# A graph attention kernel: order of the moves and the store, nine added products, weight passes

## The chip, the cores and the metric

The kernel runs on one core of one Trainium2 chip. The metric is the device time in microseconds (us); less is better. A core has these engines: TensorE multiplies matrices into PSUM banks (PE in the profile, its weight loads PEld), VectorE (DVE), ScalarE (ACT) and GpSimd (POOL) work on elements, SyncE (SP) issues the DMAs of this kernel. They run side by side and wait for each other only by semaphores, each of them in the order of its own list of instructions.

## The reference

For each of B = 32 graphs with L = 512 nodes and D = 512 features, and an integer adjacency matrix:

```python
Q = x @ Wq; K = x @ Wk; V = x @ Wv
sc = einsum('bld,bmd->blm', Q, K) / sqrt(D)
sc = where(adj == 0, -inf, sc)            # rows with no neighbour: all 0
w = softmax(sc)
y = x + einsum('blm,bmd->bld', w, V) @ Wo + bo
out = (y - mean) / sqrt(var + 1e-5) * gamma + beta
```

All of it is float32.

## The kernel before, in words

**Products.** Each float32 operand is split into a high part (`_hi`, rounded for TensorE, by ScalarE) and a low part (`_lo`, what is left, by VectorE). A product of two operands is three products, high by high, high by low and low by high, summed in one PSUM bank. All are 128 x 128 weights by 128 x 512 columns. Two weight products are made first, m_qk from Wq and Wk and m_vo from Wv and Wo (48 TensorE products each, L263 to L273); their loop goes over four row blocks c of the raw weights, waits for both low parts of the block, and goes over four banks d. After that a graph needs 192 products in four groups of 48: queries (x by m_qk), scores (queries by x), values (x by m_vo), attend (p_t by values). m_qk uses the banks `near`, m_vo the banks `far`.

**Order on TensorE.** queries and values of graph 0, then for each graph b: scores(b), queries(b+1), attend(b), values(b+1) (L277 to L281). At the end it is scores(31), values(31), attend(31).

**The way of the probabilities.** VectorE adds the mask to the scores and takes the row extremes (L412), ScalarE takes exponentials (L310), VectorE transposes within 32 x 32 blocks into the tile `blocks` (L432). SP then moves pieces with 16 DMAs (`move_blocks`, L158 to L163), each of 32 rows of 513 floats from `blocks` to `p_t[1]`, four for each of four tiles; the 513th float carries the row sums. ScalarE makes the high part (`high_pt`, L327), VectorE the low part in place (`low_pt`, L435), and attend waits for the tile's low part (L254). `inverse_sums` (L439) needs all four tiles; `output` (L449) and `moments` (L417, L420) follow on VectorE, tile by tile. ScalarE (L316) and GpSimd (L560, L563) finish the layer norm of a graph; for the last graph VectorE does the most of it, tile by tile (L523 to L533), and the four tiles are stored one by one (L211 to L216).

**Order on SP.** It is written out by hand in `graph` (L174): load x for the next graph (after this graph's residual and the former graph's outputs), load x transposed for the graph after the next, store the former graph's output (`store`, L168: waits for the store before it and for GpSimd's four tiles, L171), move the pieces (waits for the four transposes, L159), load the next adjacency matrix (L156, after this graph's masks). Every instruction on SP stands behind the waits ahead of it. `inverse_sums` waits for the store of the graph two before (L445). For the last two graphs `ahead` is 1 and 0, and loads are left out.

**Order on VectorE around the end.** The mask of graph 31 (L399), the outputs of graph 30, the softmax of graph 31, three low parts of values, `low_pt` of tile 0, the fourth value, `low_pt` of tiles 1 to 3, the inverse sums and the four output tiles. ScalarE has the same order for the high parts.

`RUN_ROOM` (L29) is the length of a row of `blocks` and of `p_t[1]` in floats; 513 of them are moved.

Of the kernel before, what the change touches and what calls it, by code (L numbers as in the profile page):

```python
# [16 lines left out]
F32 = mybir.dt.float32  # L17
F32R = mybir.dt.float32r
# [4 lines left out]
P = 128  # L23
# [2 lines left out]
Q = 32  # L26
QUADS = P // Q
RUN = 512 + 1
RUN_ROOM = 512 + 32  # L29


def graph_attention(nc, xT, x, adj, wqT, wkT, wvT, wo, bo, gamma, beta, out):
    B, L, D = x.shape
    C = D // P
# [8 lines left out]
    with ExitStack() as ctx:  # L43
        def sb(name, shape, dt=F32):
            return ctx.enter_context(nc.sbuf_tensor(name, shape, dt))

        def sem(name):
            return ctx.enter_context(nc.semaphore(name))
# [10 lines left out]

        p_t = sb("p_t_hi", [P, R, L], F32R), sb("p_t_lo", [P, R, RUN_ROOM], F32R)  # L60
        x_t_raw = sb("x_t_raw", [P, C, L])
# [4 lines left out]

        blocks = sb("blocks", [P, QUADS, RUN_ROOM])
        resid = [sb(f"resid{k}", [P, R, D]) for k in range(2)]
# [14 lines left out]
        minus_one = sb("minus_one", [P, R])  # L83
        eps = sb("eps", [P, R])

        wait_slot = sb("wait_slot", [P, 2, R, 2])
        banks = [ctx.enter_context(nc.psum_tensor(f"bank{k}", [P, 512], F32)) for k in range(8)]


        w_loaded = [sem(f"w_loaded{k}") for k in range(2 * C)]  # L90
        ln_loaded = sem("ln_loaded")
        xt_loaded = sem("xt_loaded")
        adj_loaded = sem("adj_loaded")
        x_loaded = sem("x_loaded")
        w_hi = sem("w_hi")
        w_lo = sem("w_lo")
# [46 lines left out]
        near, far = banks[:4], banks[4:]  # L143
# [6 lines left out]
        @block.sync  # L150
        def _(sp):
            def load_xt(b):
                sp.dma_start(x_t_raw[:], xT[b]).then_inc(xt_loaded, 16)

            def load_adj(b):
                sp.dma_start(adj_raw[:], adj[b]).then_inc(adj_loaded, 16)  # L156

            def move_blocks(b):  # L158
                sp.wait_ge(blocks_ready, STEPS * b + STEPS)  # L159
                for a in range(QUADS):  # L160
                    for q in range(QUADS):
                        sp.dma_start(p_t[1][Q * q:Q * q + Q, a, :RUN].bitcast(F32),  # L162
                                     blocks[Q * a:Q * a + Q, q, :RUN]).then_inc(pt_moved[a], 16)  # L163

            def load_x(b, par):
                sp.dma_start(resid[par][:], x_rows[b]).then_inc(x_loaded, 16)

            def store(b, par, first=False):  # L168
                if not first:
                    sp.wait_ge(stored, 16 * b)  # L170
                sp.wait_ge(out_ready, STEPS * b + STEPS)  # L171
                sp.dma_start(out_rows[b], y[par][:]).then_inc(stored, 16)

            def graph(b, par, ahead=2, behind=True, second=False):  # L174
                if ahead >= 1:
                    sp.wait_ge(resid_ready, STEPS * b + STEPS)
                    if behind:
                        sp.wait_ge(y_ready, STEPS * b)
                    load_x(b + 1, 1 - par)
                if ahead >= 2:  # L180
                    sp.wait_ge(xt_lo, STEPS * b + 2 * STEPS)
                    load_xt(b + 2)
                if behind:
                    store(b - 1, 1 - par, first=second)
                move_blocks(b)
                if ahead >= 1:
                    sp.wait_ge(masked, STEPS * b + STEPS)
                    load_adj(b + 1)

            for k in range(2 * C):  # L190
                for w in (2 * (k // C), 2 * (k // C) + 1):
                    c = k % C
                    sp.dma_start(w_raw[w][:, c, :], w_src[w][P * c:P * c + P, :]).then_inc(w_loaded[k], 16)
            load_xt(0)
            for row, tile in ((gamma, gamma_bc), (beta, beta_bc), (bo, bo_bc)):
                sp.dma_start(tile[:], row.rearrange("(a d) -> a d", a=1).broadcast_to([P, D])).then_inc(ln_loaded, 16)
            load_adj(0)
            sp.wait_ge(xt_lo, STEPS)
            load_xt(1)
            sp.wait_ge(w_lo, 4 * C)  # L200
            load_x(0, 0)
            graph(0, 0, behind=False)
            graph(1, 1, second=True)
            with sp.Fori(2, B - 4, 2) as b:
                graph(b, 0)
                graph(b + 1, 1)
            graph(B - 4, 0)
            graph(B - 3, 1)
            graph(B - 2, 0, ahead=1)
            graph(B - 1, 1, ahead=0)  # L210
            for i in range(R):  # L211
                if i < R - 1:
                    sp.wait_ge(last_out, i + 1)
                else:
                    sp.wait_ge(last_chunk_out, 1)
                sp.dma_start(out_rows[B - 1][:, i, :], y[1][:, i, :]).then_inc(last_stored, 16)  # L216
            sp.wait_ge(stored, 16 * (B - 1))
            sp.wait_ge(last_stored, 16 * R)

        @block.tensor  # L220
        def _(pe):
# [9 lines left out]
            def cols(k):  # L231
                return slice(P * k, P * k + P)
# [18 lines left out]
            def attend(b, half, v_just_made=False):  # L251
                (p_hi, p_lo), (v_hi_part, v_lo_part) = p_t, v
                for i in range(R):
# [6 lines left out]
                        done = pe.matmul(half[i][:], p_lo[:, i, cols(j)], v_hi_part[:, j, :], start=False, stop=(j == R - 1))  # L260
                    done.then_inc(o_ps, 1)

            for k in range(2):  # L263
                (a_hi, a_lo), (b_hi, b_lo) = w_part[2 * k], w_part[2 * k + 1]
                for c in range(C):
                    pe.wait_ge(w_lo, 2 * (C * k + c + 1))
                    for d in range(C):
                        bank = (near, far)[k][d]
                        pe.matmul(bank[:], a_hi[:, c, cols(d)], b_hi[:, c, :], start=(c == 0), stop=False)  # L269
                        pe.matmul(bank[:], a_hi[:, c, cols(d)], b_lo[:, c, :], start=False, stop=False)  # L270
                        done = pe.matmul(bank[:], a_lo[:, c, cols(d)], b_hi[:, c, :], start=False, stop=(c == C - 1))  # L271
                        if c == C - 1:
                            done.then_inc(m_ps, 1)  # L273
            queries(0, 0, near, freed=(m_lo, C))
# [113 lines left out]
        def _(dve):  # L388
            def low(dst, src, high_part, signal):
                dve.tensor_tensor(dst, src, high_part.bitcast(F32), ALU.subtract).then_inc(signal, 1)  # L390
# [56 lines left out]
            def output(b, par, half, i):  # L447
                dve.wait_ge(o_ps, STEPS * b + i + 1)
                dve.scalar_tensor_tensor(y[par][:, i, :], half[i][:], row_inv[:, par, i:i + 1],  # L449
                                         resid[par][:, i, :], ALU.mult, ALU.add).then_inc(y_ready, 1)  # L450

            for k in range(2 * C):
                for w in (2 * (k // C), 2 * (k // C) + 1):
                    dve.wait_ge(w_hi, 2 * k + w % 2 + 1)
                    low(w_part[w][1][:, k % C, :D], w_raw[w][:, k % C, :], w_part[w][0][:, k % C, :], w_lo)
# [168 lines left out]
```

## Time and profile before

| | |
|---|---|
| Runs before (3) | median 1447.9 us, 1447.41 to 1448.49 |
| Profiled execution, its time | 1448.41 us |
| Span of the profiled execution | 1446.6 us |
| TensorE busy | 1422.2 us, 98% of the span, 6240 products |
| VectorE, ScalarE, GpSimd busy | 772.1, 494.6, 584.2 us |
| Mean granted TensorE clock | 0.996 |
| DMA | 173.09 MB, 36.8% of the 16 engines' span |

The span goes from the first instruction to the last that the profiler saw; the execution's own time is 1.81 us longer. Times in rows count from the start of the span. A row of the timeline has the start, the duration, the engine, the line, the operation, out<-in, the shape, and in brackets the idle time before it and what ended it. Products on TensorE overlap: a product is shown with 0.39 us, and the next starts 0.23 us after it.

### The profile page before, as it was taken

What the parts mean: (1) busy time and instruction counts of PE and PEld (TensorE: products, weight loads), DVE (VectorE), ACT (ScalarE), POOL (GpSimd) and SP (SyncE); (2) the same over time, 40 slices, a digit from 0 to 9 for tenths busy, and PEclk for the clock granted to TensorE, in tenths of its full rate; (3) what the DMA queues carried; (4) which work ended last, traced back from release to release, by engine and by line L of the source; (5) the groups of instructions that cost most, each with busy time, mean ns of one, the idle gap of its engine ahead of it and who ended that gap; (6) DMA issues with size and microseconds to landing.
All of it is one profiled execution on the core that took longest, in us unless ns stands there. A gap on an engine that the chain in (4) does not pass through costs nothing.

```text
span 1446.6 us, 17723 instructions
## 1 busy us (share of the span) xinstructions
PE 1422.2 (98%) x6240; PEld 1175.2 (81%) x6240; DVE 772.1 (53%) x1629; ACT 494.6 (34%) x920; POOL 584.2 (40%) x518
## 2 busy tenths in 40 slices
PE   8999999999999999999999999999999999999994
PEld 6888888888888888888888888888888888888883
DVE  5455554555554555554555544555545555545554
ACT  4333333333333333233333243333243333242331
POOL 1153335553335553345543345543345543345514
PEclk9999999999999999999999999999999999999998
DMA  6233424333433343433343333334343334343322
GB/s 254 75 129 117 145 88 129 116 132 116 131 101 120 122 136 116 120 112 115 124 136 119 110 123 112 124 126 131 98 134 109 123 118 143 90 142 102 102 59 88
DMA packets 70386, 173.09 MB, mean 120 GB/s; under 512 B 10592, under 2 KB 10592, under 8 KB 62176
## 3 DMA queue, kind: packets, MB, share of 16 engines
q1 hardware_dynamic: 70368, 172.86, 36.8%
q8 instruction: 10, 0.16, 0.0%
q14 instruction: 8, 0.07, 0.0%
HBM read 105.64 MB, written 33.55 MB: 96 GB/s over the span
## 4 chain that ended last, share of the span: by engine, by line
PE 94%; SPq 1%; DVE 1%; issue 1%; POOL 1%; DMA 1%; ACT 0%; POOLq 0%; DVEq 0%
PE bank L228 23%; PE bank L227 23%; PE bank L226 23%; PE bank L259 8%; PE bank L260 8%; PE bank L258 8%; SPq L162 1%; PE bank L269 1%; PE bank L270 1%; PE bank L271 1%; DMA adj_raw<-in_adj 0%; POOL y L560 0%; POOL y L563 0%; DVE y L449 0%; DVE stats L417 0%
## 5 line engine op out<-in xcount | busy, mean ns | idle before, releaser
L550 POOL TENSOR_TENSOR var_eps<-mean_var,eps 128x4 f32<-128x4 f32 x31 | 18.5, 598 | 763.8 <-DVE mean_var L420 763.8
L258 PE MATMUL bank<-v_hi,p_t_hi 128*128 128x512 f32 x512 | 200.1, 391 | 8.4 <-DVE p_t_lo L390 8.4
L260 PE MATMUL bank<-v_hi,p_t_lo 128*128 128x512 f32 x512 | 201.7, 394 | 0.0
L259 PE MATMUL bank<-v_lo,p_t_hi 128*128 128x512 f32 x512 | 201.5, 394 | 0.0
L316 ACT ACTIVATE y<-y,neg_mean_rstd,rstd 128x512 f32<-128x512 f32 x124 | 91.0, 805 | 317.3 <-POOL neg_mean_rstd L555 317.3
L226 PE MATMUL bank<-x_t_hi,m_qk_hi 128*128 128x512 f32 x512 | 199.2, 389 | 0.0
L227 PE MATMUL bank<-x_t_lo,m_qk_hi 128*128 128x512 f32 x512 | 199.2, 389 | 0.0
L228 PE MATMUL bank<-x_t_hi,m_qk_lo 128*128 128x512 f32 x512 | 199.2, 389 | 0.0
L226 PE MATMUL bank<-m_vo_hi,x_t_hi 128*128 128x512 f32 x512 | 199.2, 389 | 0.0
L227 PE MATMUL bank<-m_vo_lo,x_t_hi 128*128 128x512 f32 x512 | 199.2, 389 | 0.0
L226 PE MATMUL bank<-x_t_hi,q_t_hi 128*128 128x512 f32 x512 | 199.2, 389 | 0.0
L227 PE MATMUL bank<-x_t_lo,q_t_hi 128*128 128x512 f32 x512 | 199.2, 389 | 0.0
L228 PE MATMUL bank<-x_t_hi,q_t_lo 128*128 128x512 f32 x512 | 199.2, 389 | 0.0
L228 PE MATMUL bank<-m_vo_hi,x_t_lo 128*128 128x512 f32 x512 | 199.2, 389 | 0.0
L310 ACT ACTIVATE probs<-bank,neg_max 128x512 f32<-128x512 f32 x128 | 88.4, 690 | 285.5 <-DVE neg_max L412 285.5
L412 DVE CUSTOM_DVE_ANT_0 bank<-bank,adj_raw 128x512 f32<-128x512 f32 x128 | 89.0, 695 | 168.1 <-issue 168.1
L546 POOL TENSOR_TENSOR resid<-resid,bo_bc 128x512 f32<-128x512 f32 x128 | 162.5, 1306 | 36.0 <-DMA resid<-in_x 36.0
L560 POOL TENSOR_TENSOR y<-y,gamma_bc 128x512 f32<-128x512 f32 x124 | 156.6, 1297 | 35.7 <-ACT y L316 35.7
L390 DVE TENSOR_TENSOR q_t_lo<-bank,q_t_hi 128x512 fp32r<-128x512 f32 x128 | 88.3, 689 | 135.2 <-ACT q_t_hi L298 135.2
L390 DVE TENSOR_TENSOR v_lo<-bank,v_hi 128x512 fp32r<-128x512 f32 x128 | 82.8, 686 | 143.7 <-ACT v_hi L298 143.7
L563 POOL TENSOR_TENSOR y<-y,beta_bc 128x512 f32<-128x512 f32 x124 | 156.2, 1294 | 0.0
L390 DVE TENSOR_TENSOR p_t_lo<-p_t_lo,p_t_hi 128x512 fp32r<-128x512 f32 x128 | 88.6, 693 | 119.6 <-ACT p_t_hi L298 119.2
(67 smaller groups left out, 2125.0 us busy)
## 6 DMA issues: line engine op xcount, KB each, us to landing
p_t_lo<-blocks SPq DMA_DIRECT2D x512, 64.1 KB, 2.0
x_t_raw<-in_xT SPq DMA_DIRECT2D x32, 1024.0 KB, 4.8
adj_raw<-in_adj SPq DMA_DIRECT2D x32, 1024.0 KB, 5.0
resid<-in_x SPq DMA_DIRECT2D x32, 1024.0 KB, 5.3
out_y<-y SPq DMA_DIRECT2D x31, 1024.0 KB, 4.4
resid<-in_wqT SPq DMA_DIRECT2D x4, 256.0 KB, 3.8
resid<-in_wkT SPq DMA_DIRECT2D x4, 256.0 KB, 4.0
y<-in_wvT SPq DMA_DIRECT2D x4, 256.0 KB, 5.6
```

The lines of the kernel that those rows point to most:

```text
L226: pe.matmul(bank[:], a_hi[:, c, a_cols], b_hi[:, c, :], start=(c == 0), stop=False)
L227: pe.matmul(bank[:], a_hi[:, c, a_cols], b_lo[:, c, :], start=False, stop=False)
L228: last = pe.matmul(bank[:], a_lo[:, c, a_cols], b_hi[:, c, :], start=False, stop=(c == C - 1))
L258: pe.matmul(half[i][:], p_hi[:, i, cols(j)], v_hi_part[:, j, :], start=(j == 0), stop=False)
L259: pe.matmul(half[i][:], p_hi[:, i, cols(j)], v_lo_part[:, j, :], start=False, stop=False)
L260: done = pe.matmul(half[i][:], p_lo[:, i, cols(j)], v_hi_part[:, j, :], start=False, stop=(j == R - 1))
L316: act.activation(y[par][:, i, :], y[par][:, i, :], ACT.Identity, bias=neg_mean_rstd[:, par, i:i + 1], scale=rstd[:, par, i:i + 1]).then_in ...
L390: dve.tensor_tensor(dst, src, high_part.bitcast(F32), ALU.subtract).then_inc(signal, 1)
L412: dve.tensor_tensor_reduce(half[i][:], half[i][:], mask_add[:, i, :], -SCALE, 3.0e38, ALU.add, ALU.min, neg_max[:, par, i:i + 1]).then_inc ...
L546: pool.tensor_tensor(resid[par][:, i, :], resid[par][:, i, :], bo_bc[:], ALU.add).then_inc(resid_ready, 1)
L560: pool.tensor_tensor(y[par][:, i, :], y[par][:, i, :], gamma_bc[:], ALU.mult).then_inc(scaled, 1)
L563: pool.tensor_tensor(y[par][:, i, :], y[par][:, i, :], beta_bc[:], ALU.add).then_inc(out_ready, 1)
```

## The change

Four edits, in one diff. Rows of `blocks` and `p_t[1]` become 576 floats long instead of 544. In `graph` on SP the store of the former graph's output goes behind the moves and behind the adjacency load. A tile `warm` (128 x 512) is cleared by VectorE as its first instruction, and TensorE multiplies it by itself nine times into the banks `far` before the weight products; nothing reads these results, and the first real product of each of these banks starts the sum afresh. In the weight products each row block c now has three passes over the four banks: high by high after the high parts are there, low by high after the first low part, high by low after the second. A bank's last product is in the third pass of the last block.

```diff
-RUN_ROOM = 512 + 32
+WARM = 9
+RUN_ROOM = 512 + 64
...
+        warm = sb("warm", [P, D], F32R)
...
+        warm_ready = sem("warm_ready")
...
-                if behind:
-                    store(b - 1, 1 - par, first=second)
                 move_blocks(b)
                 if ahead >= 1:
                     sp.wait_ge(masked, STEPS * b + STEPS)
                     load_adj(b + 1)
+                if behind:
+                    store(b - 1, 1 - par, first=second)
...
+            pe.wait_ge(warm_ready, 1)
+            for k in range(WARM):
+                pe.matmul(far[k % C][:], warm[:, cols(0)], warm[:], start=True, stop=True)
             for k in range(2):
                 (a_hi, a_lo), (b_hi, b_lo) = w_part[2 * k], w_part[2 * k + 1]
+                half = (near, far)[k]
                 for c in range(C):
+                    pe.wait_ge(w_hi, 2 * (C * k + c + 1))
+                    for d in range(C):
+                        pe.matmul(half[d][:], a_hi[:, c, cols(d)], b_hi[:, c, :], start=(c == 0), stop=False)
+                    pe.wait_ge(w_lo, 2 * (C * k + c) + 1)
+                    for d in range(C):
+                        pe.matmul(half[d][:], a_lo[:, c, cols(d)], b_hi[:, c, :], start=False, stop=False)
                     pe.wait_ge(w_lo, 2 * (C * k + c + 1))
                     for d in range(C):
-                        bank = (near, far)[k][d]
-                        pe.matmul(bank[:], a_hi[:, c, cols(d)], b_hi[:, c, :], start=(c == 0), stop=False)
-                        pe.matmul(bank[:], a_hi[:, c, cols(d)], b_lo[:, c, :], start=False, stop=False)
-                        done = pe.matmul(bank[:], a_lo[:, c, cols(d)], b_hi[:, c, :], start=False, stop=(c == C - 1))
+                        done = pe.matmul(half[d][:], a_hi[:, c, cols(d)], b_lo[:, c, :], start=False, stop=(c == C - 1))
                         if c == C - 1:
                             done.then_inc(m_ps, 1)
...
+            dve.memset(warm[:].bitcast(F32), 0.0).then_inc(warm_ready, 1)
```

## Rows read from the trace of the kernel before

**Rows 1.** The page: busy us, share of the span, instructions of TensorE

```profile
PE 1422.2 (98%) x6240; PEld 1175.2 (81%) x6240; DVE 772.1 (53%) x1629; ACT 494.6 (34%) x920; POOL 584.2 (40%) x518
```

**Rows 2.** Waits of TensorE, whole run: us in total, times, longest

```profile
PE bank L258 <- DVE p_t_lo L390: 8.4, 1, 8.4
PE bank L269 <- DVE x_t_lo L390: 6.3, 1, 6.3
```

**Rows 3.** Timeline, 0 to 20 us: start, duration, engine, line, operation

```profile
0.74 0.39 SPq L193 DMA_DIRECT2D resid<-in_wqT  x1
...
4.79 0.61 ACT L298 ACTIVATE x_t_hi<-resid 128x512 fp32r<-128x512 f32 x1
...
6.26 0.80 PE L269 MATMUL bank<-x_t_hi,v_hi 128*128 128x512 f32 x1 [6.26 <-DVE x_t_lo L390]
...
10.11 0.68 DVE L390 TENSOR_TENSOR x_t_lo<-resid,x_t_hi 128x512 fp32r<-128x512 f32 x1
...
11.25 0.40 PE L269 MATMUL bank<-x_t_hi,v_hi 128*128 128x512 f32 x1
...
19.22 0.39 PE L271 MATMUL bank<-x_t_hi,v_lo 128*128 128x512 f32 x1
```

**Rows 4.** TensorE by stretch: length, busy us (starts), granted clock, DMA, GB/s

```profile
1424.00:1425.00 1.00, 0.90 (x2) 0.50 0.52 125
1427.00:1428.00 1.00, 1.00 (x5) 0.80 0.38 94
7.00:8.00 1.00, 1.00 (x4) 1.00 1.09 393
```

**Rows 5.** Timeline of TensorE, the last product ahead of its wait

```profile
1415.27 0.39 PE L228 MATMUL bank<-m_vo_hi,x_t_lo 128*128 128x512 f32 x1
```

**Rows 6.** SP from 1360 us: one wait, and issues of the moves (timeline)

```profile
SPq L171 <- POOL y L563: 47.2, 2, 32.1
...
1374.42 10.02 SPq L162 DMA_DIRECT2D p_t_lo<-blocks  x16
...
1417.69 11.42 SPq L162 DMA_DIRECT2D p_t_lo<-blocks  x16
```

**Rows 7.** Timeline of ScalarE: the fourth piece tile of graphs 30 and 31

```profile
1385.93 0.63 ACT L298 ACTIVATE p_t_hi<-p_t_lo 128x512 fp32r<-128x512 f32 x1 [1.48 <-DMA p_t_lo<-blocks]
...
1430.55 0.63 ACT L298 ACTIVATE p_t_hi<-p_t_lo 128x512 fp32r<-128x512 f32 x1 [1.92 <-DMA p_t_lo<-blocks]
```

**Rows 8.** Timeline of VectorE: mask and last transpose, first and fourth output of graph 31

```profile
1389.64 1.23 DVE L399 TENSOR_SCALAR adj_raw<-adj_raw 128x2048 f32<-128x2048 int32 x1 [2.35 <-DMA adj_raw<-in_adj]
...
1406.43 0.71 DVE L432 STREAM_TRANSPOSE blocks<-probs 128x512 f32<-128x512 f32 x1 [0.28 <-ACT probs L310]
...
1432.04 0.75 DVE L449 SCALAR_TENSOR_TENSOR y<-bank,row_inv,resid 128x512 f32<-128x512 f32 x1
...
1439.30 0.74 DVE L449 SCALAR_TENSOR_TENSOR y<-bank,row_inv,resid 128x512 f32<-128x512 f32 x1
```

**Rows 9.** Timeline of graph 30: first low part of p_t, first product of attend

```profile
1378.96 0.69 DVE L390 TENSOR_TENSOR p_t_lo<-p_t_lo,p_t_hi 128x512 fp32r<-128x512 f32 x1
...
1382.75 0.39 PE L258 MATMUL bank<-v_hi,p_t_hi 128*128 128x512 f32 x1
```

**Rows 10.** Timeline within the loop: adjacency load on SP, its mask on VectorE

```profile
642.91 0.51 SPq L156 DMA_DIRECT2D adj_raw<-in_adj  x1
...
656.35 1.22 DVE L399 TENSOR_SCALAR adj_raw<-adj_raw 128x2048 f32<-128x2048 int32 x1
```

**Rows 11.** DMAs issued at 23.3 to 24 and 1417 to 1418: KB, us to landing

```profile
x_t_raw<-in_xT SPq DMA_DIRECT2D x1, 1024.0 KB, 4.8
resid<-in_x SPq DMA_DIRECT2D x1, 1024.0 KB, 7.5
...
out_y<-y SPq DMA_DIRECT2D x1, 1024.0 KB, 4.4
p_t_lo<-blocks SPq DMA_DIRECT2D x1, 64.1 KB, 4.1
```

## The prediction

> **What bounds the kernel now.** I read the busy shares first, then TensorE's waits, then the two places where it waits. TensorE is busy 98% of the span [rows 1], and in the whole run it waits twice: 6.3 us for the first low part of the weights, and 8.4 us, once, for the low part of the transposed probabilities (p_t) [rows 2]. Between these two waits it never stops, so nothing done there by the other engines sets the time; a microsecond is won only by starting this chain earlier, by running a product faster, or by removing the second wait and what follows it.
>
> **The beginning.** The first product starts at 6.26 us; product 13 starts at 11.25, so twelve took 4.99 us; product 48 starts at 19.22, so 35 products took 7.97 us, 0.228 us each [rows 3]. Twelve at that pace would take 2.73 us: a slow start costs 2.26 us. It looks like the lower of the two clock levels (1.2 against 2.4 GHz). At 7 to 8 us four products start in a microsecond, as at 1424 to 1425; the second stretch has a granted clock of 0.50, the first is shown as 1.00, which its pace contradicts [rows 4]. After the second wait (products resume at about 1424.1, 8.4 us after the 1415.27 product's 0.39) the clock is back for the larger part of 1427 to 1428 [rows 2, 4, 5], some 3.3 us after the restart; in the beginning the pace had turned by 10.7 to 11.25, 4.5 to 5 us after the start.
>
> **The end.** For the last graph SP holds the 16 piece moves behind the store of the graph before, and that store waits for GpSimd: the longest of two such waits is 32.1 us [rows 6]. The 16 moves run from 1417.69 to 1429.11 [rows 6], although the last blocks are transposed at 1406.43 + 0.71 = 1407.14 [rows 8]. ScalarE takes the fourth piece tile at 1430.55 [rows 7], VectorE starts its output chain at 1432.04 and its fourth tile at 1439.30 [rows 8].
>
> **The change, part by part.**
>
> *Nine products of a cleared tile.* The clearing waits for nothing; engines begin at 0.74 us [rows 3]. No row has a VectorE clear of 128x512: below it lies a 128x1 operation's size, in effect nothing, above it a 128x512 VectorE instruction, 0.71 us [rows 8]. I take 0.5, since it writes as many elements as the upper one and reads none. So the nine start at about 1.3 us (0.8 to 1.5), and at the slow interval of 4.99/12 = 0.42 us they take 3.8 us and end at about 5.1. ScalarE finishes the second high weight block at 4.79 + 0.61 = 5.40 [rows 3]; until then TensorE is idle anyway, so the nine cost nothing. With 0.2 us more on the first product they would end at 5.5, so the bound is 0.1 us of delay.
>
> *Passes reordered.* The first pass (high by high) needs no low part: real products start at 5.5 instead of 6.26. The finer waits bind nowhere later: the fourth row block's low part is there at 10.11 + 0.68 = 10.79 [rows 3], and its third pass is due after 44 products, about 15.5. The waits cost nothing, as the 8 old ones show no gap between 11.25 and 19.22. The four results of one weight product now come together at its end, about 16.6, instead of spread from 17.6; splitting them takes some 3 us, and queries start only after 96 products, at 27.5: covered.
>
> *Sum of the beginning.* Counting from the nine's start, 3.3 to 5 us of slow clock ends at 4.6 to 6.3. Of what lies behind 5.5, half is lost: 0 to 0.4, I take 0.2. Product 13 starts at 5.5 + 2.73 + 0.2 = 8.4 instead of 11.25: **2.8 us earlier** (2.4 to 3.0; 0.8 if the clock gains nothing).
>
> *Pieces first, in the loop.* The store passes 16 issues and one adjacency load on SP. Its 1 MB then leaves just after the load is issued at 642.91, and the load's mask is only due at 656.35 [rows 10], 13.4 us for two transfers of about 5. VectorE asks for this store two graphs later. Nor does SP stand longer for GpSimd: in the old order the moves and this load stood behind that wait, so by 642.91 it was over. TensorE does not wait here in any of 31 graphs, so the loop gains and loses nothing.
>
> *Pieces first, in the last graph.* The moves start at 1407.17. In the graph before they start at 1374.42 [rows 6] and ScalarE takes the fourth tile at 1385.93 [rows 7]: 11.51 us later. So the fourth tile comes at 1418.68 instead of 1430.55: **11.9 us earlier**. Behind it hangs the chain of low part, reciprocal and four output tiles on VectorE, then the last store, and all of it moves. What could be late next is TensorE: its products for values end at about 1415.5, the first tile's low part, which starts 4.54 us after the moves [rows 9, 6], so at 1411.7, and on VectorE stands behind the third value tile, is ready near 1415, so the 48 products run without a pause at 0.227 and end at 1426.6. VectorE needs the fourth result at 1439.30 − 11.9 = 1427.4: 0.8 us of slack. So the end follows VectorE. The store, now behind the moves, is issued when they end, at 1417.2, hardly other than before, and its 4.4 us [rows 11] are over by 1422, before the last stores.
>
> *Rows of 576 instead of 544 floats.* Same pieces, same bytes, another start for each row. No row shows such a pitch. SP issues a move every 10.02/16 = 0.63 us, and the last of them has landed when ScalarE takes its tile, 2.1 us after its issue (1384.44 − 0.63 to 1385.93 [rows 6, 7]): issuing sets the pace, and a row's start should not matter for that. I take 0, between −0.1 and +0.5 us at the end.
>
> **Sum:** 2.8 + 11.9 = 14.7 us. The profiled execution took 1448.41 us; less 14.7 that is 1433.7, and as it stands 0.5 above the median of 1447.9, the median after is **1433.2**.
>
> **Rivals.** *The clock gains nothing from the nine* (zeros, or an ill-placed start): only 0.8 us remain of the beginning, 1435.2. For: the clock's rise is seen at 3.3 and at up to 5 us. Against: with either the nine cover most of it. 0.10. *The store still meets the pieces:* issued at the end of the moves, its data share the queue with the last ones. Before, the move issued right behind the store landed after 4.1 us [rows 11] instead of some 2.1; 2 us more on the fourth tile give 1435.2. Against: here the pieces are ahead. 0.05.
>
> *The load suffers from the store behind it.* Of two loads issued one behind the other the first landed after 4.8 us and the second after 7.5 [rows 11], so they did not share evenly: the first went first. In graph 30 the mask of graph 31 is made at 1389.64 after an idle wait for that load [rows 8]. If the two shared evenly, the load would land by up to 4.4 us later (a store's own time [rows 11]), VectorE's outputs and masks would slip, and catching up (each score tile has 2.7 us, needs 1.5) leaves about 1.1 us: 1434.3. The Trainium skill, DMA: Bandwidth & Descriptors, section "Two DMAs through the same engine are not ordered", says that transfers in a queue start in order but are pipelined, and nothing orders them across the engines. By that rule this case would come; the pair of loads speaks against it. 0.04.
>
> *Slower: the wider rows slow each move.* Place: p_t's four tiles in each graph. At 1378.96 + 0.69 the first low part is ready, its product starts at 1382.75 [rows 9], 3.1 us of slack; the fourth is ready near 1387.3 [rows 7] and due three tiles of 2.72 later, 1390.9: 3.6 us. It decides from 3.6/16 = 0.23 us more per move (0.86 instead of 0.63). From 0.25 on, 31 graphs lose more than the 14.7 us; at twice the issue time each loses 6.5 us, some 200 in all: 1634. Against: each move still carries 32 rows. 0.02. *The order doesn't decide:* something else holds the last pieces; then only the beginning counts, 1445.1. Against: SP's wait for GpSimd is the only thing ahead of them. 0.02.
>
> **The numbers.** The forecast has 0.77, by itself 1431.8 to 1435. The range goes on to the two dearer rivals and the pitch's bound, 1437.0, and down to 1431.6: 0.3 us for a beginning without any slow real product and quicker pieces, and about the 1.1 us that lie between the three runs of before. A measurement tells 0.2% (2.9 us) from no change: faster 0.96, within it 0.02, slower 0.02.
>
> **What would show it.** Right: nine products from about 1.3 us; the first real one near 5.5, product 13 near 8.4; no wait of TensorE for p_t; the fourth piece tile at ScalarE 11.5 us after the moves' start; the last store's line before its moves gone; granted clock 1.00 through the last products. Wrong: slow intervals past 6.5 us; moves over 0.7 us apart; a new wait of TensorE inside the loop; a mask in graph 30 later against its scores.

## The result and the profile after

The changed kernel takes 1430.74 us, median of four (1430.38 to 1431.32), against 1448.2 for the kernel before (four executions): ratio 0.9881, interval 0.9864 to 0.9898. That is 17.5 us less where 14.7 were forecast, and 0.9 us below the range. The profiled execution took 1430.38 us, with a span of 1428.6.

First TensorE's waits of the changed kernel, over the whole run, as [rows 2]:

```profile
PE bank L269 <- DVE warm L463: 1.5, 1, 1.5
```

Both old waits are gone. Its beginning in the timeline, as [rows 3]:

```profile
0.93 0.48 DVE L463 MEMSET warm<- 128x512 f32 x1 [0.93 <-PEq L630]
...
1.47 4.00 PE L269 MATMUL bank<-warm 128*128 128x512 f32 x9 [1.47 <-DVE warm L463]
...
8.30 0.39 PE L276 MATMUL bank<-x_t_hi,v_hi 128*128 128x512 f32 x1
```

The clearing took 0.48 us, where 0.5 was taken. The first real product starts at 5.43, and product 13 at 8.30 instead of 11.25 [rows 3]: 2.95 us. Now the end on SP, ScalarE and VectorE, as [rows 6 to 8]:

```profile
1400.02 0.71 DVE L443 STREAM_TRANSPOSE blocks<-probs 128x512 f32<-128x512 f32 x1 [0.28 <-ACT probs L321]
...
1400.76 10.29 SPq L165 DMA_DIRECT2D p_t_lo<-blocks  x16
1411.36 0.39 SPq L175 DMA_DIRECT2D out_y<-y  x1
...
1412.52 0.63 ACT L309 ACTIVATE p_t_hi<-p_t_lo 128x512 fp32r<-128x512 f32 x1 [1.58 <-DMA p_t_lo<-blocks]
...
1414.00 0.75 DVE L460 SCALAR_TENSOR_TENSOR y<-bank,row_inv,resid 128x512 f32<-128x512 f32 x1
...
1421.27 0.74 DVE L460 SCALAR_TENSOR_TENSOR y<-bank,row_inv,resid 128x512 f32<-128x512 f32 x1
```

The moves start as soon as the last transpose is done, and the fourth tile reaches ScalarE 11.76 us later. The output chain starts at 1414.00 instead of 1432.04 [rows 8], 18.04 us earlier. Of these, 6.41 are there when the last transpose starts (1400.02 against 1406.43), 11.63 come after it. The beginning gave 2.95 of the 6.41. So **3.46 us were won between, in the loop**, where the prediction had nothing.

Where in the loop, the costliest groups of TensorE on the page show (count, busy us, mean ns). Behind the arrow stand the moving operand, then the weights. The kernel before:

```profile
L258 PE MATMUL bank<-v_hi,p_t_hi 128*128 128x512 f32 x512 | 200.1, 391 | 8.4 <-DVE p_t_lo L390 8.4
L260 PE MATMUL bank<-v_hi,p_t_lo 128*128 128x512 f32 x512 | 201.7, 394 | 0.0
L259 PE MATMUL bank<-v_lo,p_t_hi 128*128 128x512 f32 x512 | 201.5, 394 | 0.0
L226 PE MATMUL bank<-x_t_hi,m_qk_hi 128*128 128x512 f32 x512 | 199.2, 389 | 0.0
```

and the changed kernel:

```profile
L261 PE MATMUL bank<-v_hi,p_t_hi 128*128 128x512 f32 x512 | 199.3, 389 | 0.0
L263 PE MATMUL bank<-v_hi,p_t_lo 128*128 128x512 f32 x512 | 199.2, 389 | 0.0
L262 PE MATMUL bank<-v_lo,p_t_hi 128*128 128x512 f32 x512 | 199.2, 389 | 0.0
```

All other groups of 512 products had 389 ns before too; only the attend products did not. The timeline of one graph before, the first product of each of the four attend tiles and the first product after them:

```profile
641.10 0.39 PE L258 MATMUL bank<-v_hi,p_t_hi 128*128 128x512 f32 x1
...
643.82 0.39 PE L258 MATMUL bank<-v_hi,p_t_hi 128*128 128x512 f32 x1
...
646.59 0.39 PE L258 MATMUL bank<-v_hi,p_t_hi 128*128 128x512 f32 x1
...
649.31 0.39 PE L258 MATMUL bank<-v_hi,p_t_hi 128*128 128x512 f32 x1
...
652.09 0.39 PE L226 MATMUL bank<-m_vo_hi,x_t_hi 128*128 128x512 f32 x1
```

Each start less the one above it is the time of a tile's twelve products: tiles 0 and 2 take 2.72 us, tiles 1 and 3 take 2.77 and 2.78. The same in the changed kernel:

```profile
636.62 0.39 PE L261 MATMUL bank<-v_hi,p_t_hi 128*128 128x512 f32 x1
...
639.34 0.39 PE L261 MATMUL bank<-v_hi,p_t_hi 128*128 128x512 f32 x1
...
642.06 0.39 PE L261 MATMUL bank<-v_hi,p_t_hi 128*128 128x512 f32 x1
...
644.78 0.39 PE L261 MATMUL bank<-v_hi,p_t_hi 128*128 128x512 f32 x1
...
647.50 0.39 PE L229 MATMUL bank<-m_vo_hi,x_t_hi 128*128 128x512 f32 x1
```

All four take 2.72. That is 0.11 us less per graph, some 3.5 us in 32 graphs: the missing term in size and place.

### The profile page after: what moved, and what is told of

It is laid out like the page before. It is cut to its first block, busy times and chain, and to the rows that moved or that the text cites. A ratio compares the mean times of both kernels' runs of the same rounds, so it can differ in the third digit from the quotient of the medians.

```text
span 1428.6 us, 17742 instructions
## 1 busy us (share of the span) xinstructions
PE 1418.9 (99%) x6249; PEld 1173.8 (82%) x6249; DVE 771.6 (54%) x1630; ACT 492.8 (34%) x920; POOL 584.7 (41%) x518
## 4 chain that ended last, share of the span: by engine, by line
PE 95%; DVE 1%; SPq 1%; issue 1%; DMA 1%; POOL 0%; ACT 0%; POOLq 0%; DVEq 0%; ACTq 0%
PE bank L231 23%; PE bank L230 23%; PE bank L229 23%; PE bank L262 8%; PE bank L263 8%; PE bank L261 8%; SPq L165 1%; PE bank L276 1%; PE bank L282 1%; PE bank L279 1%; DMA adj_raw<-in_adj 0%; DVE y L460 0%; DVE stats L428 0%; PE bank L269 0%; DVE blocks L443 0%
```

## The experiments

Times are medians beside runs of the kernel before on the same chip, which gave 1448.64 us for the first four, 1447.86 for the next four, 1448.62 for the last four. The theory was that TensorE loads p_t's low part as weights, and that with rows of 544 floats (2176 bytes, 8.5 x 256) tiles 1 and 3 lie where this is slower, while with 576 (9 x 256) none does. The rival was that the store's new place freed the loop. "Tiles" below are the twelve products of one attend tile, with their time in us.

**Each part alone.** Rows alone:

```diff
-RUN_ROOM = 512 + 32
+RUN_ROOM = 512 + 64
```

> The kernel before with rows of 576 floats, nothing else. Theory (TensorE reads p_t's low part as weights, and tiles 1 and 3 of the 544-float rows are read slower): the attend tiles take 2.72 us each instead of 2.72, 2.77, 2.72, 2.77, so 0.11 us less per graph, 3.4 us less in all: 1444.8. Rival (the loop's gain came from the store's new place): no change, 1448.2, odd tiles still 2.77.

Measured 1444.47 (0.9973, 0.9962 to 0.9983), tiles of 2.72 throughout. That is 4.2 us less by the medians, 2.5 to 5.5 by the interval, where 3.4 was expected; in the trace the stretch from product 13 to the last transpose is 3.4 us shorter than before (11.37 to 1403.17, against 11.25 to 1406.43). All but the rows:

```diff
-RUN_ROOM = 512 + 64
+RUN_ROOM = 512 + 32
```

> The changed kernel with rows of 544 floats again. Theory (slower reading of tiles 1 and 3): 3.4 us more than the changed kernel, 1434.1, and odd attend tiles at 2.77 us. Rival (order of the store): 1430.7 and all tiles 2.72.

Measured 1434.13 (0.9903), tiles 2.72 and 2.77 by turns. The order on SP alone:

```diff
-                if behind:
-                    store(b - 1, 1 - par, first=second)
                 move_blocks(b)
...
+                if behind:
+                    store(b - 1, 1 - par, first=second)
```

> The kernel before with the store behind the moves and the load, nothing else. The prediction's chain gives 11.9 us less, 1436.3, with odd attend tiles still 2.77 us. Rival (end held by TensorE, whose end moves 10.3 us): 1437.9. Rival (the store's place also sets the loop's pace): 1432.9 with tiles of 2.72.

Measured 1436.75 (0.9921): 11.9 us less, and the odd tiles still at 2.77. From product 13 to the last transpose the trace has 10.63 to 1405.78, as long as before. The order gives the end and nothing in the loop. The beginning alone, old rows and old order (both edits taken back from the changed kernel):

> The kernel before with the nine products and the three passes, old rows and old order on SP. The prediction's beginning gives 2.8 us less, 1445.4, and the wait of TensorE for p_t in the last graph stays at 8.4 us. Rival (an earlier beginning is swallowed at the end): 1448.2, with a longer wait there.

Measured 1446.54 (0.9989, 0.9979 to 0.9998), 2.1 us less; the wait for p_t stayed at 8.4. Product 13 starts at 8.12, so 3.1 us are won at the beginning. A part of this is lost at the end of the profiled execution: its timeline of SP,

```profile
1414.06 0.39 SPq L175 DMA_DIRECT2D out_y<-y  x1
1414.50 12.38 SPq L165 DMA_DIRECT2D p_t_lo<-blocks  x16
```

shows the moves behind the store take 12.38 us instead of 11.42 [rows 6]. Alone they take 10.0 to 10.3.

**Which rows, and whose reading.** The low part of p_t alone goes back to 544 floats, `blocks` stays at 576:

```diff
-        p_t = sb("p_t_hi", [P, R, L], F32R), sb("p_t_lo", [P, R, RUN_ROOM], F32R)
+        p_t = sb("p_t_hi", [P, R, L], F32R), sb("p_t_lo", [P, R, 512 + 32], F32R)
```

> The changed kernel with rows of 544 floats in p_t's low part alone; the rows of the tile blocks stay at 576. Theory (TensorE's reading of p_t's low part): odd attend tiles 2.77 us again, 3.4 us more, 1434.1. Rival (the transposes' writing or the moves' reading of blocks): tiles 2.72 and 1430.7.

Measured 1434.24 (0.9902), tiles 2.72 and 2.77: `blocks`, its transposes and the reading side of the moves have no part in it. Then the start of the tile is moved by 128 bytes, and its pitch (the length of a row) kept:

```diff
-        p_t = sb("p_t_hi", [P, R, L], F32R), sb("p_t_lo", [P, R, RUN_ROOM], F32R)
+        p_t_hi = sb("p_t_hi", [P, R, L], F32R)
+        gap_a = sb("gap_a", [P, 32])
+        p_t = p_t_hi, sb("p_t_lo", [P, R, RUN_ROOM], F32R)
+        gap_b = sb("gap_b", [P, 32])
```

> The changed kernel with p_t's low part begun 128 bytes later in each partition, by an unused gap of 32 floats ahead of it; rows stay at 576 floats. Theory (the start of a row within 256 bytes decides; rows of 576 floats give all four tiles the same start, and a shift by 128 bytes gives all four the slow one): all attend tiles 2.77 us, 128 x 0.055 = 7.0 us more, 1437.7. Rival (only the distance between rows counts): tiles 2.72, 1430.7.

Measured 1437.49 (0.9926). The timeline of one graph:

```profile
640.00 0.39 PE L264 MATMUL bank<-v_hi,p_t_hi 128*128 128x512 f32 x1
...
642.77 0.39 PE L264 MATMUL bank<-v_hi,p_t_hi 128*128 128x512 f32 x1
...
645.55 0.39 PE L264 MATMUL bank<-v_hi,p_t_hi 128*128 128x512 f32 x1
```

All four tiles are slow, with the pitch of the changed kernel. So the pitch matters only through where a row starts. Next, rows of 528 floats, 8.25 x 256 bytes (`RUN_ROOM = 512 + 16`):

> The changed kernel with rows of 528 floats: the four tiles of p_t's low part start at 0, 64, 128 and 192 bytes (within 256) from the first tile's place. Theory (start within 256 bytes, 128 off is slow): tile 2 at 2.77 us for certain; tiles 1 and 3 between 2.72 and 2.77 or as slow. With tile 2 alone 1.75 us more, 1432.5; with three slow tiles 5.2 us more, 1436. Rival (only multiples of 128 bytes off are slow): tiles 1 and 3 at 2.72.

Measured 1436.22 (0.9917). In the timeline tiles 0 to 3 take 2.72, 2.77, 2.79 and 2.76 us:

```profile
682.94 0.39 PE L261 MATMUL bank<-v_hi,p_t_hi 128*128 128x512 f32 x1
...
685.66 0.39 PE L261 MATMUL bank<-v_hi,p_t_hi 128*128 128x512 f32 x1
...
688.43 0.39 PE L261 MATMUL bank<-v_hi,p_t_hi 128*128 128x512 f32 x1
...
691.22 0.39 PE L261 MATMUL bank<-v_hi,p_t_hi 128*128 128x512 f32 x1
...
693.98 0.39 PE L229 MATMUL bank<-m_vo_hi,x_t_hi 128*128 128x512 f32 x1
```

So 64 and 192 bytes off are slow too, nearly as slow as 128. Then every tile is begun 128 bytes later (`gap = sb("gap", [P, 32])` ahead of the first):

> The changed kernel with every tile begun 128 bytes later, by an unused gap of 32 floats ahead of the first. If a slow start is a matter of the weights' address by itself: every product 0.0046 us slower, 6249 x 0.0046 = 29 us more, 1459. If it is a matter of how weights and moving operand lie to each other: nothing changes, 1430.7, all groups of twelve 2.72 us.

Measured 1430.82 (0.9879), all tiles 2.72. The address by itself does not matter; where it lies to something else does. Is that the weights loaded before, or the moving operand? For this both parts of p_t are moved, with all that lies behind them, and the values are not (the same gap ahead of both parts of p_t):

> The changed kernel with both parts of p_t begun 128 bytes later (a gap of 32 floats ahead of the high part); values, queries and x stay. If a product is slower because its weights start differently from the weights before it: both parts of p_t still start alike, so attend tiles 2.72 us and 1430.7. If it is because the weights start differently from the moving operand (values): all attend products are slower, 48 a graph, tiles above 2.77 us, at least 7 us more, 1437.7 or later.

Measured 1439.47 (0.9938), tiles of 2.79. The attend groups:

```profile
L262 PE MATMUL bank<-v_hi,p_t_hi 128*128 128x512 f32 x512 | 202.3, 395 | 0.0
L264 PE MATMUL bank<-v_hi,p_t_lo 128*128 128x512 f32 x512 | 202.0, 394 | 0.0
L263 PE MATMUL bank<-v_lo,p_t_hi 128*128 128x512 f32 x512 | 201.9, 394 | 0.0
```

All three are slow, though weights follow weights that lie alike. So the partner lies ahead of p_t. In the last graph of this run, when the third tile is made, the other engines work only on p_t, on PSUM banks and on tiles behind p_t; of the tiles ahead of it only the values are in use, by TensorE. The first product of the third tile and that of the fourth:

```profile
1423.86 0.40 PE L262 MATMUL bank<-v_hi,p_t_hi 128*128 128x512 f32 x1
...
1426.65 0.39 PE L262 MATMUL bank<-v_hi,p_t_hi 128*128 128x512 f32 x1
```

This tile takes 2.79 us as well. So what counts is how the weights lie to the **moving operand**, the values: a distance of whole 256 bytes costs nothing, 64, 128 or 192 bytes more do. (The values and p_t's high part lie ahead of the low part, in pieces of 8192 bytes, so without a gap its tile 0 is whole 256s away from them.) The price is not a plain sum: with only the low part off, three products (a triple) cost 0.055/4 = 0.014 us more, with both parts off 0.07/4 = 0.018. From one start to the next the traces have, on average, 227 ns for every attend product of the changed kernel. With the low part alone moved it is 227 behind high by high, 232 behind the product ahead of the low part's and 234 behind the low part's own; with both parts moved 232 to 233 behind each. One weight tile out of place thus slows two products. Why that is so stays open, and no run moved the values alone.

**The two halves of the beginning.** Without the nine products (the loop over `WARM` and its wait left out):

> The changed kernel without the nine products of the cleared tile; the three passes stay. If the nine are what takes the slow start away: first real product at 5.45 us as now, product 13 some 2 us later than 8.30, at about 10.4, and 2.0 us more, 1432.7 (1.4 to 2.6 by when the clock rises). If the passes bring the gain alone: 1430.7.

Measured 1432.39 (0.9887), 1.65 us more; the first real product starts at 5.30 and product 13 at 10.22. The nine products with the old passes (the former loop put back):

> The changed kernel with the nine products but the old order of the weight products, each row block waiting for both low parts. First real product at about 6.2 us instead of 5.43, its pace fast from the start: 0.8 us more, 1431.5. Rival (a pause between the nine and the first real product lets the clock fall back): product 13 near 11, 1433.5.

Measured 1432.11 (0.9884), but the four executions lie in pairs: 1431.03 and 1431.10, 1433.12 and 1433.24. The profiled one is of the second pair:

```profile
1.46 4.21 PE L269 MATMUL bank<-warm 128*128 128x512 f32 x9 [1.46 <-DVE warm L459]
6.23 0.79 PE L276 MATMUL bank<-x_t_hi,v_hi 128*128 128x512 f32 x1 [0.56 <-DVE x_t_lo L397]
...
10.24 0.48 PE L276 MATMUL bank<-x_t_hi,v_hi 128*128 128x512 f32 x1
10.56 0.40 PE L277 MATMUL bank<-x_t_lo,v_hi 128*128 128x512 f32 x1
```

After a pause of 0.56 us the products went on at the slow interval until 10.3. Both the expectation and its rival came true, each in half of the executions; why the halves differ stays open. The pause is not the only way to a late end of the slow start. Two kernels with the beginning of the changed one, without a pause, had it too in their profiled executions. With p_t's low part at 544:

```profile
5.47 1.91 PE L276 MATMUL bank<-x_t_hi,v_hi 128*128 128x512 f32 x4
7.18 1.24 PE L279 MATMUL bank<-x_t_hi,v_lo 128*128 128x512 f32 x4
...
9.17 0.62 PE L276 MATMUL bank<-x_t_hi,v_hi 128*128 128x512 f32 x2
```

Its slow intervals last to 7.56 us and product 13 starts at 9.17; with every tile begun 128 bytes later it is 7.12 and 8.97. Whether the pause adds to this is not shown: no run has the pause alone.

**A further step.** Here the inverse sums of the last graph are taken tile by tile, so that the first output need not wait for the fourth tile:

```diff
-            for i in range(1, R):
-                low_pt(B - 1, i)
-            inverse_sums(B - 1, 1)
+            low_pt(B - 1, 1)
+            low_pt(B - 1, 2)
...
+                if i == 1:
+                    low_pt(B - 1, R - 1)
+                dve.reciprocal(row_inv[:, 1, i:i + 1], p_t[1][:, i, L:L + 1].bitcast(F32)).then_inc(inv_ready, 1)
+                dve.wait_ge(inv_ready, B + i)
```

> The changed kernel with the inverse row sums of the last graph taken tile by tile, so that the first output tile no longer stands behind the fourth tile's low part on VectorE. The chain of outputs, which now starts at 1414.00 and whose fourth tile stands 0.9 us behind TensorE's last product, then follows TensorE: fourth output near 1420.4 instead of 1421.27, 0.8 us less, 1429.9. Rival (VectorE's four tiles of 2.42 us set the end in any case): 1430.7.

Measured 1430.15 (0.9873, 0.9856 to 0.9889; 1430.02 to 1430.34), 0.6 us below the changed kernel's median, too little to be told from it by the intervals. Its timeline shows why it isn't 0.8:

```profile
1412.63 0.75 DVE L460 SCALAR_TENSOR_TENSOR y<-bank,row_inv,resid 128x512 f32<-128x512 f32 x1
...
1415.07 0.68 DVE L401 TENSOR_TENSOR p_t_lo<-p_t_lo,p_t_hi 128x512 fp32r<-128x512 f32 x1
...
1421.09 0.75 DVE L460 SCALAR_TENSOR_TENSOR y<-bank,row_inv,resid 128x512 f32<-128x512 f32 x1
```

The chain starts 1.4 us sooner, but VectorE now has the fourth low part within it and a reciprocal in each tile; the fourth output comes at 1421.09 against 1421.27. So VectorE's own work sets the end, as the rival said.

## Why the prediction was right and wrong

**The beginning** was right in its mechanism: 2.95 us in the trace for 2.8, product 13 at 8.30 for 8.4, the clearing 0.48 us for 0.5. That it came so close is in part luck. In the nine traces with this beginning product 13 starts between 8.12 and 9.17, which is 3.1 to 2.1 us earlier than the 11.25 of before, and the sign "slow intervals past 6.5 us" came in two of them: the nine products do not always cover the slow start. They bring more than half of the gain (1.65 us by the run without them), the passes most of the rest, besides closing the pause behind the nine. One reading was wrong and changed nothing: at 7 to 8 us two products start (7.29 and 7.71), not four. The number in brackets in [rows 4] counts all products under way in a stretch; at 1424 to 1425 it is also two that start, so the pace is the same.

**The end** was right: 11.9 us forecast, 11.9 by the run with the order alone, 11.63 in the trace of the changed kernel. The fourth tile came 11.76 us after the moves' start (11.51 forecast), and VectorE, not TensorE, holds the end, as the further step showed. No slow restart is left; TensorE in the stretch of the last attend has the granted clock of 1.00 (rows as [rows 4]):

```profile
1409.00:1420.00 11.00, 11.00 (x50) 1.00 0.39 127
```

**The loop under the new order** was right: no change by the run with the order alone.

**The failed step** is "Rows of 576 instead of 544 floats … I take 0, between −0.1 and +0.5 us at the end". The term measures 3.4 to 3.5 us less (1434.13 and 1434.24 against 1430.74), outside both bounds; by the run with the rows alone it is 4.2 us, 3.4 in its trace. The step costed who moves the rows, SP and the DMA queue, and left out who reads them. TensorE loads p_t's low part as weights for 512 products, 256 of them of odd tiles, and TensorE is the bound: some 14 ns for each of the 256 are some 3.5 us. The row for it stood on the page of before, 391 to 394 ns for the attend products against 389 for every other group, and was not read; "a microsecond is won only by … running a product faster" named the place and was not followed up. With 3.5 us added the sum is 18.2, against 17.5 by the medians and 18.0 between the two profiled executions. A slip beside it changed nothing: the two amounts named for the lower end of the range, 0.3 and 1.1, give 1431.8 and not 1431.6.

**The rivals.** That the clock gains nothing did not come; the run with the old passes shows how near it lies. The load did suffer from the store behind it: it landed after 6.9 us, 5.1 before, and graph 31's mask came at 1385.08 after 4.15 us of idle, where 2.35 were [rows 8]. So the reading of two loads [rows 11], that the one ahead goes first, does not hold for a load with a store behind it. The Trainium skill, DMA: Bandwidth & Descriptors, section "Two DMAs through the same engine are not ordered", says that the transfers of a queue start in order but are pipelined, and this trace agrees. The issues of 1378 to 1379 us (KB, us to landing):

```profile
adj_raw<-in_adj SPq DMA_DIRECT2D x1, 1024.0 KB, 6.9
out_y<-y SPq DMA_DIRECT2D x1, 1024.0 KB, 10.1
```

The late load cost nothing at the end, as the 3.46 us before the last transpose are those of the rows: VectorE caught up. The moves did not slow down: 10.29 us for 16.

## What to carry to other kernels

Where TensorE is the bound, compare the mean of its groups of one shape on the page: a few ns on one group may point to the place of its operands, and a pitch or a start that keeps weights and moving operand whole 256 bytes apart may give them back at no cost. When a tile's layout changes, cost every reader of it, not only the instruction the edit is aimed at. Put a transfer that waits for a late engine behind those whose data are ready, and look at the last round for it, where nothing covers the wait.

## What was not expected of the hardware

Weights and moving operand hinder each other by the place of their rows: 14 to 18 ns on three products, which take 680 together. The Trainium skill, TensorE: Matmul & The Clock Gate, section "Part 2: What happens when you issue a matmul", says that the two have independent read ports, so that loading the next weights takes no read bandwidth from the running product. By that the kernels with p_t moved would have taken 1430.7 us, and they took 1437.49 and 1439.47. The measurement decides.

The slow start of TensorE differs from execution to execution: with the former beginning it ended some 2.7 us after the first product in the run with the order alone and 5.3 in that with the rows alone. With the nine ahead it ended some 4.0 us after the first of them in the changed kernel, 6.1 with p_t's low part at 544, and 8.8 where a pause followed the nine. In none of these stretches does the granted clock of the rows show it, it reads 1.00 as in [rows 4]; the intervals do.
